# Straight-line code in place of two engine loops, in a kernel of token ranking, attention and spline layers

## The chip, the cores and the metric

One core of a Trainium2 chip runs the whole kernel. The time is in device microseconds (us) of that core, from the first to the last instruction of one launch; lower is better. The kernel is written instruction by instruction: each engine has its own program and its own sequencer, and engines meet only at semaphores.

## The reference

The input is x, 8 sequences of 750 tokens with 192 features, in float32.

```python
T = int(N * 0.7)                                   # 525 of 750 tokens are kept
xn = layernorm(x) * gamma + beta
idx = top_k(xn @ w + b, T)                         # sorted by score
h = x[idx]
q, k, v = split(layernorm(h) @ qkv_w.T + qkv_b)    # 12 heads of 16
rel = rel_pos_emb[clip(s - t, -16, 16) + 16]
attn = softmax((q @ k.T + q . rel) * 16 ** -0.5)
h = h + (attn @ v) @ out_w.T + out_b
h = h + spline(spline(layernorm(h), w1), w2)       # 192 -> 512 -> 192, 16 cubic B-spline bases each
```

## The kernel before, in words

There are three stages, one after the other, each a block of programs for TensorE (PE), VectorE (DVE), ScalarE (ACT), GpSimd (POOL) and SyncE (SP, which issues nearly all DMAs).

`select_and_prepare` ranks the tokens, scatters the rows in sorted order to DRAM and turns the spline weights into two-part float16 form.

`attention` does one batch per turn. A turn has 51 steps of scores (four tiles of 128 queries for six heads each, three packed steps for the 13 tail queries, and four tiles for the other six heads) and 62 items (the steps and the tails of keys). For each item TensorE makes scores (L754 to L759), VectorE finds their least value (L1019), ScalarE takes the exponential (L968), TensorE turns the result (L773), ScalarE and VectorE split it into a high and a low part (L986 and L993), and TensorE multiplies both by the values (L790, L792). This pipeline is three steps deep, with three banks of scores. `AT_STEP` hangs the projections of the next batch, the output projection of the last one and the scores of key tails onto given steps. SyncE meanwhile stores and reloads the skewed bands of relative scores, the stacked parts of queries and keys, the results of the last batch and the tokens of the next (L1127). The order on each engine is written out by hand in its `turn(b, more)`.

`spline_layers` does one unit of 384 tokens per turn, 11 units in all. A turn has six chunks of spline bases. ScalarE and VectorE make a chunk's bases (L1777 is the last product), and TensorE multiplies them with the first layer's weights for unit u (L1671 to L1673) and with the second layer's for unit u - 1 (L1692, L1694).

Two helpers run the turns. In `loop_batches` turn 0 and turn 7 are written out, and turns 1 to 6 are one `Fori` loop (L1209), which every engine runs for itself with its own register as counter. In `loop_units` turns 1 and 10 are written out and turns 2 to 9 are one loop (L1908). Nothing but the semaphores ties the engines' loops together. Semaphores are never reset at a turn's end, but for the one of GpSimd's own chain: `Count.at(b, k)` gives the value to wait for, `b * per + k + 1 + credit`. Where `b` is a Python number this is a constant. Inside a loop it is an expression over the counter register, which the sequencer works out ahead of the wait (`ALU_OP` and `FUSED_REGOPS` in the trace). DRAM addresses that depend on `b` or `u` are made in the same way.

`settle(eng)` adds one to a semaphore `stood` that nobody waits for. It stands between or behind register waits in helpers that all turns use, the written-out ones too.

```python
def settle(eng):
    eng.sem_inc(stood, 1)
...
        with eng.Fori(1, B - 1) as b:
            turn(b, True)
```

Of the kernel before, what the change touches and what calls it, by code (L numbers as in the profile page):

```python
# [14 lines left out]
B, N, D = 8, 750, 192  # L15
# [381 lines left out]
def attention(nc, sb, pb, sem, qkv_w, qkv_b, out_w, out_b, rel, sorted_dram, parts_dram, skew_dram, h2_dram,  # L397
# [136 lines left out]
    tables = sem("tables")  # L534
    stood = sem("stood")
    pool_chain = sem("pool_chain2")

    def settle(eng):

        eng.sem_inc(stood, 1)  # L540

# [77 lines left out]
    def pe_job(pe, kind, j, base, b, setup=False):  # L619
# [9 lines left out]
        else:  # L629
# [5 lines left out]
            if (kind, j) == ("D", 0):  # L635
                pe.wait_ge(shifts_ready, 1)
        if kind in "XA" and j == 2:
            settle(pe)
        if kind == "K":
# [257 lines left out]
    def norm_moments(dve, b, which):  # L897
        dve.wait_ge(stats_ready, norm_no(b, which))
        settle(dve)
        for i in range(NT):  # L900
            ins = nc.vector.bn_aggr(moments[:, which, i, :], stats[:, i, :])
        ins.then_inc(vsummed, 1)

    def norm_root(pool, chain, b, which):

        pool.wait_ge(vsummed, norm_no(b, which))
        settle(pool)
        chain(nc.gpsimd.tensor_scalar(var[:, :], moments[:, which, :, 1:2].rearrange("p i o -> p (i o)"), LN_EPS, None,
                                      ALU.add))
        chain(nc.gpsimd.tensor_tensor(rstd[:, :], var[:, :], mhalf[:, :], ALU.pow))  # L910
        chain(nc.gpsimd.tensor_tensor(nt_[:, :], rstd[:, :], rstd[:, :], ALU.mult))
        chain(nc.gpsimd.tensor_tensor(nt_[:, :], nt_[:, :], var[:, :], ALU.mult))
        chain(nc.gpsimd.tensor_scalar(nt_[:, :], nt_[:, :], -0.5, 1.5, ALU.mult, ALU.add))
        nc.gpsimd.tensor_tensor(rstd[:, :], rstd[:, :], nt_[:, :], ALU.mult).then_inc(rstd_ready, 1)

    def norm_scale(pool, b, which):
        src = ht if which == 0 else h2
        pool.wait_ge(rstd_ready, norm_no(b, which))
        settle(pool)
        for i in range(NT):  # L920
            ins = nc.gpsimd.tensor_scalar(xn[:, i, :], src[:, i, :], moments[:, which, i, 0:1], rstd[:, i:i + 1],
                                          ALU.subtract, ALU.mult)
        ins.then_inc(xn_ready, 1)
# [11 lines left out]
    def split_a(act, b, s):  # L935

        if s == Q:
            act.wait_ge(job_free, new_no(b, "QK", 3) + 1)
        else:
            act.wait_ge(keys_shifted.sem, keys_shifted.at(b, 1 if s == KLO else 3))  # L940
        if s == Q:
            for out in parts_out:
                act.wait_ge(out.sem, b * 16)
                settle(act)
        nc.scalar.activation(part(s, 0), whole(SRC[s]), ACT.Copy).then_inc(split1.sem, 1)
# [10 lines left out]
    def split_d(pool, b, s):  # L956
        pool.wait_ge(split3.sem, split3.at(b, s))
        settle(pool)
        nc.gpsimd.tensor_tensor(part(s, 2), whole(REST[s]), part(s, 1), ALU.subtract).then_inc(split4.sem, 1)
# [37 lines left out]
    def split_values(pool, chain, b, half):  # L997

        v = V[:, :, half * HALF:(half + 1) * HALF].rearrange("p j (h d) -> p j h d", d=HD)
        vs = [VS[:, :, half * NH2:(half + 1) * NH2, 1 + q * HD:1 + (q + 1) * HD] for q in range(3)]  # L1000
        pool.wait_ge(value_tail.sem, value_tail.at(b, 0))
        settle(pool)
        if not (isinstance(b, int) and b == 0):
            pool.wait_ge(weighed.sem, weighed.at(b - 1, ITEMS - 1 if half else TITEM))
        settle(pool)
        chain(nc.gpsimd.tensor_copy(vs[0], v))
        chain(nc.gpsimd.tensor_tensor(v, v, vs[0], ALU.subtract))
        chain(nc.gpsimd.tensor_copy(vs[1], v))
        nc.gpsimd.tensor_tensor(vs[2], v, vs[1], ALU.subtract).then_inc(values_split.sem, 1)
# [34 lines left out]
    def normalise(pool, chain, b, gi):  # L1044

        rows, heads = o_shape(gi)
        kind, a, i = GROUPS[gi]
        pool.wait_ge(o_read.sem, o_read.at(b, gi))
        if gi == 0:
            pool.wait_ge(job_free, job_no(b, "A", 2) + 1)  # L1050
        settle(pool)
        o = OR[0:rows, gi % 2, 0:heads, :]
        v = [o[:, :, 1 + q * HD:1 + (q + 1) * HD] for q in range(3)]
        c0 = a * HALF if kind == "M" else a * PACK * HD
        out = attn[0:rows, i, c0:c0 + heads * HD].rearrange("p (h d) -> p h d", d=HD)
        chain(nc.gpsimd.tensor_tensor(v[0], v[0], v[1], ALU.add))
        chain(nc.gpsimd.tensor_tensor(v[0], v[0], v[2], ALU.add))
        nc.gpsimd.tensor_tensor(out, v[0], bcast(rinv[0:rows, gi % 2, 0:heads], HD), ALU.mult)\
          .then_inc(normed.sem, 1)

    def spread(pool, b, zb):
# [4 lines left out]
        pool.wait_ge(u_out[zb % 2].sem, u_out[zb % 2].at(b, 16 * (zb // 2) - 1))  # L1066
        settle(pool)
        u = U[:, (zb % 2) * NH2:(zb % 2 + 1) * NH2, :]
# [5 lines left out]
    def spread_tails(pool, b):  # L1074

        pool.wait_ge(ut_out.sem, ut_out.at(b, -1))
        settle(pool)
        u = U[:, 2 * NH2:UT_, :]
# [4 lines left out]
    def store_rows(sp, b, zb):  # L1083
        sp.wait_ge(u_part.sem, u_part.at(b, zb))
        sp.wait_ge(u_ready.sem, u_ready.at(b, zb))
        settle(sp)
        z = z_in[zb % 2]
# [4 lines left out]
    def load_band(sp, b, zb):  # L1092

        u = u_out[zb % 2]
        sp.wait_ge(u.sem, u.at(b, 16 * (zb // 2) + 15))
        settle(sp)
        n = LAST[BAND[zb - 2]][0] - (0 if zb >= 2 else STEPS)
# [7 lines left out]
    def store_tail_rows(sp, b):  # L1105
        sp.wait_ge(ut_part.sem, ut_part.at(b, 0))
        sp.wait_ge(ut_ready.sem, ut_ready.at(b, 0))
        settle(sp)
        sp.wait_ge(zt_in.sem, zt_in.at(b, -1))
        sp.dma_start(skew_dram[:, 2 * NH2:UT_, 127:SKEW], U[:, 2 * NH2:UT_, :]).then_inc(ut_out.sem, 16)  # L1110

    def load_tail_band(sp, b):

        sp.wait_ge(ut_out.sem, ut_out.at(b, 15))
        settle(sp)
        if not (isinstance(b, int) and b == 0):
# [21 lines left out]
    def load_stack(sp, b, c, s):  # L1138

        if c == 0:  # L1140
            sp.wait_ge(parts_out[s].sem, parts_out[s].at(b, 15))
            settle(sp)
        for g, k in enumerate(COPIES[0 if s == Q else 1]):
# [3 lines left out]
    def store_results(sp, b):  # L1147
        sp.wait_ge(xn_ready, norm_no(b, 1))
        settle(sp)
        for t, dram in ((h2, h2_dram), (xn, x2_dram)):  # L1150
# [7 lines left out]
    def residual(pool, b):  # L1158

        pool.wait_ge(ht_in.sem, ht_in.at(b, 31))  # L1160
        pool.wait_ge(job_free, job_no(b, "O", 2) + 1)
        settle(pool)
        nc.gpsimd.tensor_tensor(hres[:, :, :], ht[:, :, :], bo[:, :].unsqueeze(1).broadcast_to([128, NT, D]),
                                ALU.add).then_inc(hres_ready.sem, 1)

    def shift_keys(pool, b, high):
# [3 lines left out]
        else:  # L1170
            pool.wait_ge(job_free, new_no(b, "QK", 7) + 1)
        settle(pool)
        for c in range(2):
# [4 lines left out]
    def repeat_tail_tokens(pool, b):  # L1178

        pool.wait_ge(job_free, new_no(b, "X", 2) + 1)  # L1180
        settle(pool)
        nc.gpsimd.tensor_copy(xTT[:, :, :, :], xT[:, :, KT:T].unsqueeze(2).broadcast_to([HALF, 2, NH2, TAIL]))\
          .then_inc(tail_tokens.sem, 1)

    def mask_tail_queries(pool, b):

        pool.wait_ge(job_free, new_no(b, "QK", 3) + 1)
        settle(pool)
        for c in range(2):
# [3 lines left out]
    def pack_tail_queries(pool, b):  # L1193
# [3 lines left out]
        if not (isinstance(b, int) and b == 0):  # L1197
            pool.wait_ge(scored.sem, scored.at(b - 1, TSTEP))
        settle(pool)
        for x in range(PACK):  # L1200
# [3 lines left out]
    def loop_batches(eng, turn, chain=None):  # L1204

        turn(0, True)
        if chain:
            chain.rewind()
        with eng.Fori(1, B - 1) as b:  # L1209
            turn(b, True)  # L1210
# [8 lines left out]
    with nc.Block() as block:  # L1219

        @block.sync
        def _(sp):
# [27 lines left out]
            def turn(b, more):  # L1250
# [7 lines left out]
                if more:  # L1258
                    sp.wait_ge(hres_ready.sem, hres_ready.at(b, 0))
                    sp.wait_ge(xn_ready, norm_no(b, 0))  # L1260
                    settle(sp)
                    load_tokens(sp, b + 1)
# [10 lines left out]
                if more:  # L1273
                    sp.wait_ge(scored.sem, scored.at(b, TSTEP))
                    settle(sp)
                    load_stack(sp, b + 1, 0, Q)
# [282 lines left out]
def spline_layers(nc, sb, pb, sem, h2_dram, x2_dram, w2_dram, p2_dram, W1S, w1_unscale, ident, out):  # L1559
# [49 lines left out]
    par_ready, limits = sem("par_ready"), sem("limits")  # L1609
    w2_in, p2_in, const3, stood = sem("w2_in"), sem("p2_in3"), sem("const3"), sem("stood3")  # L1610

# [23 lines left out]
    def slot(ch):  # L1635

        return {A: 0, BB: 1}[ch] if isinstance(ch, str) else ch % 2

    def settle(eng):

        eng.sem_inc(stood, 1)

# [216 lines left out]
    def pool_x(pool, u):  # L1859
        pool.wait_ge(x_in, 16 * (u + 1))  # L1860
        if not (isinstance(u, int) and u == 0):
            pool.wait_ge(xt_done, 2 * u)
        settle(pool)
        nc.gpsimd.tensor_copy(xb[:, :, :, :], x2l[:, :, 128:D].unsqueeze(3).broadcast_to([128, UT, 64, 2]))\
          .then_inc(xb_ready, 1)

    def pool_out(pool, u):

        pool.wait_ge(sum_ready, u + 1)
        settle(pool)  # L1870
        nc.gpsimd.tensor_tensor(low[:, :, :], low[:, :, :], p2row[:, :].unsqueeze(1).broadcast_to([128, UT, D]),  # L1871
                                ALU.mult).then_inc(scaled, 1)
        pool.wait_ge(scaled, u + 1)
        pool.wait_ge(h_in, 16 * (u + 1))
        settle(pool)
        nc.gpsimd.tensor_tensor(low[:, :, :], low[:, :, :], h2l[:, :, :], ALU.add).then_inc(out_ready, 1)
# [6 lines left out]
    def sp_x(sp, u):  # L1883
        if not (isinstance(u, int) and u == 0):
            sp.wait_ge(xb_ready, u)
            settle(sp)
            sp.wait_ge(xt_done, 2 * u)
# [17 lines left out]
    def loop_units(eng, turn):  # L1905

        turn(1)
        with eng.Fori(2, UNITS - 1) as u:  # L1908
            turn(u)
# [214 lines left out]
```

## Time and profile before

| what | value |
|---|---|
| time, median of 3 runs | 2484.36 us (2482.54 to 2485.44) |
| profiled execution, its own time | 2488.55 us |
| its span, first to last instruction | 2486.8 us |
| mean granted TensorE clock | 0.904 |
| busy: PE, DVE, ACT, POOL | 1955.8, 1969.6, 1509.4, 634.0 us |
| attention turns | about 331 to 1286 us of the span |
| spline stage | about 1290 us to the end |

The span is the time from the first to the last instruction of the one execution that was profiled. Busy times count an engine's own instructions; register operations, branches, semaphore and DMA-issuing instructions are the sequencer's and are not counted. An engine name with a q behind it (PEldq, DVEq, SPq) is that sequencer's.

### The profile page before, as it was taken

Reading aid. Unit: us, or ns where it says so; the run is one execution under the profiler, and the core shown is the slowest. Engines: PE = TensorE matmul, PEld = TensorE weight load, DVE = VectorE, ACT = ScalarE, POOL = GpSimd, SP = SyncE. Lnnn points to the kernel's source line nnn. Section 1 sums busy time; section 2 is a strip of 40 time slices with the busy share of each in tenths; the row PEclk is TensorE's granted clock in tenths of the full one; section 3 lists DMA queues with packets and bytes.
Section 4 is the critical chain, followed back from the end, with each engine's and each line's share of the span. In section 5 each row is a group of like instructions: output and inputs, shape, how many; then the busy total and the mean of one; then the engine's idle time right before and its main releaser. Section 6 shows DMA issues by size and latency. Waiting matters only on the chain. (4 is left out here: it accounts for less than half of the span.)

```text
span 2486.8 us, 47331 instructions
## 1 busy us (share of the span) xinstructions
PE 1955.8 (79%) x16840; PEld 1457.7 (59%) x16840; DVE 1969.6 (79%) x3270; ACT 1509.4 (61%) x2231; POOL 634.0 (25%) x914
## 2 busy tenths in 40 slices
PE   0311358897979797979874999999999999999977
PEld 0211347776767676767762565665666656666555
DVE  5986157786767676767865589989989899999997
ACT  3322246675757575757656567677677676776763
POOL 1234635544445454545411000000000100000000
PEclk9655689998989898989986999999999999999998
DMA  4255464655555555454603000000000000000000
GB/s 130 94 133 162 79 145 98 144 124 119 123 120 116 127 114 129 113 130 111 149 17 135 1 6 11 5 14 9 5 9 5 14 9 5 9 5 10 10 1 15
DMA packets 198426, 171.19 MB, mean 69 GB/s; under 512 B 23093, under 2 KB 194054, under 8 KB 197014
## 3 DMA queue, kind: packets, MB, share of 16 engines
q1 hardware_dynamic: 192097, 163.74, 27.7%
q0 software_dynamic: 4608, 4.66, 0.7%
q8 instruction: 106, 1.74, 0.3%
q14 instruction: 90, 0.74, 0.1%
q10 hardware_dynamic: 1525, 0.31, 0.1%
HBM read 98.26 MB, written 70.36 MB: 68 GB/s over the span
## 5 line engine op out<-in xcount | busy, mean ns | idle before, releaser
L1692 PE MATMUL L<-W2S,E 128*128 128x384 f16 x2112 | 538.5, 333 | 54.7 <-DVE E L1777 39.2
L1694 PE MATMUL L<-W2S,E 128*128 128x192 f16 x2112 | 525.5, 250 | 0.0
L1777 DVE TENSOR_TENSOR E<-E,SP 128x3072 f16<-128x3072 f16 x242 | 434.3, 1799 | 0.0
L993 DVE SCALAR_TENSOR_TENSOR PTL<-TB,PTH 128x512 f16<-128x512 f32 (+1 forms) x496 | 300.1, 611 | 138.8 <-ACT PTH L986 105.0
L968 ACT ACTIVATE P<-S,least 128x512 f32<-128x512 f32 x408 | 278.3, 682 | 149.1 <-DVE P L1019 113.6
L1671 PE MATMUL L<-E,W1S 128*128 128x384 f16 x1056 | 346.7, 328 | 13.3 <-DVE E L1777 12.1
L986 ACT ACTIVATE PTH<-TB 128x512 f16<-128x512 f32 (+1 forms) x496 | 265.9, 537 | 142.9 <-PE TB L773 130.6
L1672 PE MATMUL L<-E,W1S 128*128 128x384 f16 x1056 | 346.5, 328 | 0.0
L1673 PE MATMUL L<-E,W1S 128*128 128x384 f16 x1056 | 346.3, 328 | 0.0
L1692 PEld LDWEIGHTS L<-W2S,E 128*128 128x128 f16 x2112 | 210.0, 99 | 210.1 <-DVE E L1777 51.1
L1019 DVE TENSOR_SCALAR_CACHE_REDUCE P<-S,least_tail 128x512 f32<-128x512 f32 x408 | 301.6, 739 | 16.8 <-issue 16.4
L773 PE MATMUL TB<-ident,P 128*128 128x128 f32 x1632 | 275.9, 295 | 7.8 <-ACT P L968 7.4
L1850 ACT ACTIVATE SP<-BS 128x1536 f16<-128x1536 f32 x66 | 97.9, 1483 | 232.3 <-DVE BS L1734 232.3
L790 PE MATMUL O<-VS,PTH 128*128 128x49 bf16 x1536 | 134.6, 188 | 104.5 <-DVE PTL L993 82.8
L1694 PEld LDWEIGHTS L<-W2S,E 128*128 128x128 f16 x2112 | 210.2, 100 | 0.7
L773 PEld LDWEIGHTS TB<-ident,P 128*128 128x128 f32 x1632 | 186.1, 148 | 14.1 <-ACT P L968 8.3
L790 PEld LDWEIGHTS O<-VS,PTH 128*128 128x128 f16 x1536 | 106.8, 99 | 144.7 <-DVE PTL L993 113.1
L755 PE MATMUL S<-Z,ident 128*128 128x144 f32 (+2 forms) x816 | 185.2, 310 | 0.0
L1871 POOL TENSOR_TENSOR low<-low,p2row 128x576 f32<-128x576 f32 x11 | 16.9, 1538 | 620.4 <-DVE low L1791 620.4
L1746 DVE TENSOR_SCALAR E<-C 128x1536 f16<-128x1536 f16 x220 | 130.4, 610 | 51.1 <-PE L L1673 51.1
L755 PEld LDWEIGHTS S<-Z,ident 128*128 128x128 f32 x816 | 149.8, 204 | 12.5 <-issue 0.3
L1671 PEld LDWEIGHTS L<-E,W1S 128*128 128x128 f16 x1056 | 103.9, 98 | 84.9 <-issue 10.2
(265 smaller groups left out, 4139.7 us busy)
## 6 DMA issues: line engine op xcount, KB each, us to landing
skew_dram<-U SPq DMA_DIRECT2D x64, 480.0 KB, 5.1
Z<-skew_dram SPq DMA_DIRECT2D x64, 480.0 KB, 4.3
QKS<-parts_dram SPq DMA_DIRECT2D x288, 98.4 KB, 5.2
parts_dram<-XP SPq DMA_DIRECT2D x24, 590.6 KB, 4.7
ST<-in_L_ffn_w_dram SPq DMA_DIRECT2D x4, 1536.0 KB, 18.4
ST<-in_L_ffn_w_dram SPq DMA_DIRECT2D x2, 3072.0 KB, 17.4
w_dram<-W2S SPq DMA_DIRECT2D x2, 3072.0 KB, 13.8
W2S<-w_dram SPq DMA_DIRECT2D x2, 3072.0 KB, 13.8
```

The costliest lines, as they stand in the source:

```text
L755: last = nc.tensor.matmul(out[:, w0:w1], ident[:, :], Z[:, tile, w0 - t0 + REL:w1 - t0 + REL], start=False, stop=True)
L773: last = nc.tensor.transpose(turned_bank(k, 128, KT)[:, 128 * j:128 * (j + 1)], P[:, n % 3, 128 * j:128 * (j + 1)], ident[:, :])
L968: nc.scalar.activation(P[:, n % 3, :], S[:, slot(n):slot(n) + KT], ACT.Exp, bias=least[:, gi % 4, x:x + 1], scale=-1.0).then_inc(exped.sem, 1)
L986: nc.scalar.activation(PTH[0:rows, k % 2, 0:cols], turned_bank(k, rows, cols), ACT.Copy, scale=PSCALE)\
L993: nc.vector.scalar_tensor_tensor(PTL[0:rows, k % 2, 0:cols], turned_bank(k, rows, cols), PSCALE, PTH[0:rows, k % 2, 0:cols], ALU.mult, ALU ...
L1019: nc.vector.tensor_scalar(P[:, n % 3, :], S[:, slot(n):slot(n) + KT], least_tail[:, gi % 4, x:x + 1], 3.0e38, ALU.min, ALU.min, accum_out= ...
L1671: nc.tensor.matmul(o, W1S[:, kt, m, 0, :], E[:, e, 0, k, :], start=(kt == 0), stop=False)
L1672: nc.tensor.matmul(o, W1S[:, kt, m, 0, :], E[:, e, 1, k, :], start=False, stop=False)
L1673: last = nc.tensor.matmul(o, W1S[:, kt, m, 1, :], E[:, e, 0, k, :], start=False, stop=last_k)
L1692: nc.tensor.matmul(L2[:, o:o + 2 * D], E[:, m % 2, 0, k, t], w, start=(m == 0 and k == 0), stop=False)
L1694: last = nc.tensor.matmul(L2[:, o + D:o + 2 * D], E[:, m % 2, 1, k, t], W2S[:, :, m * CP + k, 0, :], start=False, stop=last_k)
L1777: nc.vector.tensor_tensor(out, at, by, ALU.mult).then_inc(basis_ready, 1)
```

## The change

Both helpers run all their turns in a Python loop, so every turn is written out as straight-line code in the program, and `b` and `u` are numbers everywhere: waits are on constants and addresses are fixed. `settle` and its semaphores are taken out of both stages. Order of instructions on each engine, tiles, buffers, semaphores that are waited for, and the arithmetic stay as they were. The removals of `settle` are alike; some of them:

```diff
@@ -1206,7 +1178,7 @@
         turn(0, True)
         if chain:
             chain.rewind()
-        with eng.Fori(1, B - 1) as b:
+        for b in range(1, B - 1):
             turn(b, True)
             if chain:
                 chain.rewind()
@@ -1905,7 +1867,7 @@
     def loop_units(eng, turn):
 
         turn(1)
-        with eng.Fori(2, UNITS - 1) as u:
+        for u in range(2, UNITS - 1):
             turn(u)
         turn(UNITS - 1)
...
-    def settle(eng):
-
-        eng.sem_inc(stood, 1)
...
-        if kind in "XA" and j == 2:
-            settle(pe)
...
     def norm_moments(dve, b, which):
         dve.wait_ge(stats_ready, norm_no(b, which))
-        settle(dve)
...
     def store_rows(sp, b, zb):
         sp.wait_ge(u_part.sem, u_part.at(b, zb))
         sp.wait_ge(u_ready.sem, u_ready.at(b, zb))
-        settle(sp)
...
     def pool_out(pool, u):
 
         pool.wait_ge(sum_ready, u + 1)
-        settle(pool)
```

## Rows read from the trace of the kernel before

**Rows 1.** Waits by engine: engine, line, waited for: us, times, longest.
```profile
DVE PTL L993 <- issue: 29.5, 5, 6.4
ACT P L968 <- issue: 29.4, 5, 6.4
PE O L790 <- issue: 20.2, 3, 7.4
```

**Rows 2.** Timeline, 564.0 to 571.6: start, us, engine, line, [idle before <-releaser].
```profile
564.50 0.69 DVE L993 SCALAR_TENSOR_TENSOR PTL<-TB,PTH 128x512 f16<-128x512 f32 x1 [0.21 <-ACT PTH L986]
570.07 0.69 ACT L968 ACTIVATE P<-S,least 128x512 f32<-128x512 f32 x1 [5.36 <-issue]
570.75 0.29 DVE L993 SCALAR_TENSOR_TENSOR PTL<-TB,PTH 78x128 f16<-78x128 f32 x1 [5.56 <-issue]
...
571.22 0.22 PE L790 MATMUL O<-VS,PTH 128*128 128x49 bf16 x1 [6.82 <-DVE PTL L993]
```

**Rows 3.** Line L1209: operation xcount: ns min/median/max, first and last start us.
```profile
L1209 PEldq COMPARE_BRANCH  x6: 79/6682/7373, 564.2 to 1190.8; - x6
...
L1209 DVEq COMPARE_BRANCH  x6: 59/72/72, 564.6 to 1191.2; - x6
```

**Rows 4.** Windows: A:B us, busy (xcount) of five engines, PEclk, DMA share, GB/s.
```profile
331.37:446.32 114.95, 98.55 (x1113) 84.51 (x1112) 89.32 (x245) 76.14 (x146) 57.13 (x83) 0.95 0.48 111
446.32:562.27 115.95, 101.03 (x1140) 86.69 (x1140) 91.31 (x251) 76.89 (x150) 61.65 (x96) 0.96 0.59 130
562.27:1188.87 626.60, 521.28 (x5696) 445.59 (x5696) 458.73 (x1251) 385.93 (x746) 308.15 (x480) 0.91 0.55 120
```

**Rows 5.** Windows, turns 1 and 2 in three parts each, cut at L1019 starts.
```profile
446.32:449.27 2.95, 2.06 (x27) 1.45 (x28) 2.82 (x8) 2.38 (x6) 0.00 (x0) 1.00 1.16 250
449.27:495.30 46.03, 37.29 (x393) 32.99 (x394) 33.95 (x105) 25.17 (x49) 28.62 (x50) 0.89 0.65 141
495.30:562.27 66.97, 61.69 (x724) 52.25 (x722) 54.53 (x140) 49.34 (x97) 33.03 (x47) 1.00 0.53 117
562.27:570.98 8.71, 2.00 (x25) 1.38 (x25) 2.94 (x8) 2.51 (x6) 0.00 (x0) 0.79 1.16 185
570.98:619.40 48.42, 39.57 (x391) 34.72 (x392) 34.37 (x105) 25.08 (x48) 27.59 (x49) 0.82 0.46 116
619.40:687.95 68.55, 63.28 (x726) 53.54 (x724) 54.52 (x140) 49.58 (x97) 34.05 (x48) 0.98 0.52 117
```

**Rows 6.** Windows, the same 25 steps of turn 0 and of turn 1.
```profile
385.84:444.61 58.77, 53.42 (x637) 45.82 (x636) 46.94 (x118) 42.97 (x84) 29.15 (x38) 1.00 0.53 114
501.60:560.56 58.96, 53.86 (x639) 46.04 (x638) 46.95 (x118) 42.92 (x84) 29.11 (x38) 1.00 0.53 116
```

**Rows 7.** Waits, 474 to 496 (turn 1).
```profile
DVE stats L894 <- DMA ht<-sorted_dram: 3.4, 1, 3.4
```

**Rows 8.** Windows of the spline stage: unit 1, units 2 to 8, unit 7, stretch of unit 2.
```profile
1448.45:1549.05 100.60, 95.65 (x678) 62.94 (x679) 95.04 (x76) 69.72 (x75) 7.54 (x3) 1.00 0.03 10
1549.05:2261.94 712.89, 678.29 (x4746) 446.40 (x4747) 664.47 (x526) 513.96 (x557) 35.27 (x21) 0.99 0.03 9
2059.21:2159.85 100.64, 95.58 (x679) 62.98 (x679) 94.81 (x76) 71.94 (x78) 8.91 (x3) 1.00 0.03 9
1594.80:1598.20 3.40, 3.26 (x14) 1.98 (x15) 3.40 (x4) 2.48 (x3) 0.00 (x0) 0.50 0.00 0
```

**Rows 9.** Line L1908: operation xcount: ns min/median/max, first and last start us.
```profile
L1908 PEldq COMPARE_BRANCH  x8: 76/208/232, 1602.9 to 2315.7; - x8
```

**Rows 10.** DMA queue that brings instructions, 446 to 562: packets, MB, share.
```profile
q8 instruction: 10, 0.16, 0.6%
```

**Rows 11.** The same and the other such queue, 1448 to 1549 (unit 1).
```profile
q8 instruction: 5, 0.08, 0.4%
q14 instruction: 2, 0.02, 0.1%
```

**Rows 12.** The same, 1549.05 to 2261.94 (units 2 to 8).
```profile
q8 instruction: 3, 0.05, 0.0%
```

More of the change, by code:

```diff
@@ L534, in attention @@
     tables = sem("tables")
-    stood = sem("stood")
     pool_chain = sem("pool_chain2")
-    def settle(eng):
-        eng.sem_inc(stood, 1)
     def tile_rows(i):
@@ L918, in norm_scale @@
         pool.wait_ge(rstd_ready, norm_no(b, which))
-        settle(pool)
         for i in range(NT):
@@ L943, in split_a @@
                 act.wait_ge(out.sem, b * 16)
-                settle(act)
         nc.scalar.activation(part(s, 0), whole(SRC[s]), ACT.Copy).then_inc(split1.sem, 1)
@@ L957, in split_d @@
         pool.wait_ge(split3.sem, split3.at(b, s))
-        settle(pool)
         nc.gpsimd.tensor_tensor(part(s, 2), whole(REST[s]), part(s, 1), ALU.subtract).then_inc(split4.sem, 1)
@@ L1001, in split_values @@
         pool.wait_ge(value_tail.sem, value_tail.at(b, 0))
-        settle(pool)
         if not (isinstance(b, int) and b == 0):
             pool.wait_ge(weighed.sem, weighed.at(b - 1, ITEMS - 1 if half else TITEM))
-        settle(pool)
         chain(nc.gpsimd.tensor_copy(vs[0], v))
@@ L1050, in normalise @@
             pool.wait_ge(job_free, job_no(b, "A", 2) + 1)
-        settle(pool)
         o = OR[0:rows, gi % 2, 0:heads, :]
@@ L1066, in spread @@
         pool.wait_ge(u_out[zb % 2].sem, u_out[zb % 2].at(b, 16 * (zb // 2) - 1))
-        settle(pool)
         u = U[:, (zb % 2) * NH2:(zb % 2 + 1) * NH2, :]
@@ L1076, in spread_tails @@
         pool.wait_ge(ut_out.sem, ut_out.at(b, -1))
-        settle(pool)
         u = U[:, 2 * NH2:UT_, :]
@@ L1095, in load_band @@
         sp.wait_ge(u.sem, u.at(b, 16 * (zb // 2) + 15))
-        settle(sp)
         n = LAST[BAND[zb - 2]][0] - (0 if zb >= 2 else STEPS)
@@ L1107, in store_tail_rows @@
         sp.wait_ge(ut_ready.sem, ut_ready.at(b, 0))
-        settle(sp)
         sp.wait_ge(zt_in.sem, zt_in.at(b, -1))
@@ L1114, in load_tail_band @@
         sp.wait_ge(ut_out.sem, ut_out.at(b, 15))
-        settle(sp)
         if not (isinstance(b, int) and b == 0):
@@ L1141, in load_stack @@
             sp.wait_ge(parts_out[s].sem, parts_out[s].at(b, 15))
-            settle(sp)
         for g, k in enumerate(COPIES[0 if s == Q else 1]):
@@ L1148, in store_results @@
         sp.wait_ge(xn_ready, norm_no(b, 1))
-        settle(sp)
         for t, dram in ((h2, h2_dram), (xn, x2_dram)):
@@ L1161, in residual @@
         pool.wait_ge(job_free, job_no(b, "O", 2) + 1)
-        settle(pool)
         nc.gpsimd.tensor_tensor(hres[:, :, :], ht[:, :, :], bo[:, :].unsqueeze(1).broadcast_to([128, NT, D]),
@@ L1171, in shift_keys @@
             pool.wait_ge(job_free, new_no(b, "QK", 7) + 1)
-        settle(pool)
         for c in range(2):
@@ L1180, in repeat_tail_tokens @@
         pool.wait_ge(job_free, new_no(b, "X", 2) + 1)
-        settle(pool)
         nc.gpsimd.tensor_copy(xTT[:, :, :, :], xT[:, :, KT:T].unsqueeze(2).broadcast_to([HALF, 2, NH2, TAIL]))\
@@ L1187, in mask_tail_queries @@
         pool.wait_ge(job_free, new_no(b, "QK", 3) + 1)
-        settle(pool)
         for c in range(2):
@@ L1198, in pack_tail_queries @@
             pool.wait_ge(scored.sem, scored.at(b - 1, TSTEP))
-        settle(pool)
         for x in range(PACK):
@@ L1260, in turn @@
                     sp.wait_ge(xn_ready, norm_no(b, 0))
-                    settle(sp)
                     load_tokens(sp, b + 1)
@@ L1274, in turn @@
                     sp.wait_ge(scored.sem, scored.at(b, TSTEP))
-                    settle(sp)
                     load_stack(sp, b + 1, 0, Q)
@@ L1609, in spline_layers @@
     par_ready, limits = sem("par_ready"), sem("limits")
-    w2_in, p2_in, const3, stood = sem("w2_in"), sem("p2_in3"), sem("const3"), sem("stood3")
+    w2_in, p2_in, const3 = sem("w2_in"), sem("p2_in3"), sem("const3")
     def no(u, ch):
@@ L1637, in slot @@
         return {A: 0, BB: 1}[ch] if isinstance(ch, str) else ch % 2
-    def settle(eng):
-        eng.sem_inc(stood, 1)
     def pe_x(pe, u, part):
@@ L1862, in pool_x @@
             pool.wait_ge(xt_done, 2 * u)
-        settle(pool)
         nc.gpsimd.tensor_copy(xb[:, :, :, :], x2l[:, :, 128:D].unsqueeze(3).broadcast_to([128, UT, 64, 2]))\
@@ L1869, in pool_out @@
         pool.wait_ge(sum_ready, u + 1)
-        settle(pool)
         nc.gpsimd.tensor_tensor(low[:, :, :], low[:, :, :], p2row[:, :].unsqueeze(1).broadcast_to([128, UT, D]),
@@ L1874, in pool_out @@
         pool.wait_ge(h_in, 16 * (u + 1))
-        settle(pool)
         nc.gpsimd.tensor_tensor(low[:, :, :], low[:, :, :], h2l[:, :, :], ALU.add).then_inc(out_ready, 1)
@@ L1885, in sp_x @@
             sp.wait_ge(xb_ready, u)
-            settle(sp)
             sp.wait_ge(xt_done, 2 * u)
```

## The prediction

> **What bounds the kernel now.** I read the windows by turn first, then the waits that end in "issue", then the timeline at one turn's end, then the line of the loop itself, then the instruction queues.
>
> In the attention no engine is full: in a turn of 115.95 us TensorE is busy 101.03, VectorE 91.31, ScalarE 76.89 [rows 4]. The three hand a step round in a ring, so a turn lasts as long as that ring and its stops. The windows are cut at the first L1019 of each turn. Turn 0 (straight code) takes 114.95 us and turn 1 takes 115.95. Turn 1 is the loop's first pass: it is entered by falling through, not by a branch. Turns 2 to 6 are each entered by the branch back, and together take 626.60, which is 125.32 each [rows 4]. The work is the same (about 1140 matmuls and 251 VectorE instructions a turn). So something costs 9.4 us in each turn behind a branch, and it is not the register code, which turn 1 has too.
>
> The waits name it: VectorE and ScalarE each stood 5 times with no semaphore open, 29.5 and 29.4 us together, and TensorE has 3 such waits of up to 7.4 [rows 1]. Five is the number of branches taken. In the timeline of the first one the reader sees VectorE and ScalarE stop together, at 565.2, and go on at 570.75 and 570.07, both released by "issue"; TensorE's next product comes at 571.22 [rows 2]. On TensorE's sequencer the branch itself lasts 6682 ns in the median, but 79 ns where it is not taken; VectorE's branch reads as 72 ns taken and 59 at least, and its hole comes right behind it [rows 3]. All engines stand at once, so nothing covers it.
>
> In the spline stage TensorE is busy 95.65 and VectorE 95.04 of 100.60 us; both set the pace [rows 8].
>
> **The attention, branches removed.** Turn 2 against turn 1, in three parts [rows 5]. The head, with the branch in it: 8.71 against 2.95, so 5.76 us of standing. The next part, up to the step where the next batch's projections begin: 48.42 against 46.03, 2.39 us; TensorE's granted clock is 0.82 there against 0.89, so more of it is spent at the lower level (1.2 GHz) after the engine stood. The rest: 68.55 against 66.97, 1.58 us, at 0.98 against 1.00. Sum 9.73. The five turns as a whole give 626.60 - 5 x 115.95 = 46.85 us [rows 4]. That is the first term.
>
> Is turn 1 a fair picture of an unlooped turn in the middle? It carries its own stops: without the hole, VectorE comes to the statistics of the next tokens before they have landed and waits 3.4 us for them [rows 7]. This is what is late next, and it is in the 115.95 already. Turn 1 follows a turn that had no hole, as turns 2 to 6 will after the change, and SyncE enters it behind the same stack of loads. So I take turn 1 for all of them. Bounds: turn 0's 114.95 from below (it lacks 27 matmuls and one reading of outputs, about a microsecond), and from above a turn that gives back the head alone.
>
> **The attention, register waits and settle.** Over the same 25 steps straight turn 0 takes 58.77 us and looped turn 1 58.96 [rows 6]: 0.19 us, with two fewer matmuls recorded. The sequencers do their arithmetic while the engine is in its last instruction. Six turns at 0.19 are 1.1 us. Bounds: nothing, and 6 x (115.95 - 114.95) = 6 us. `settle` is in turn 0 too, so no row shows its absence; it is a semaphore increment by a sequencer that is mostly merged with a wait, and I cost it at 0. It hides behind the instruction in execution, and if that cover were gone it would cost at most a branch's 72 ns [rows 3] at some 20 places on VectorE, ScalarE and TensorE in a turn's chain, 1.4 us a turn, 11 us in all. No row is near that, so I keep 0 to 2 us. SyncE and GpSimd lose address and wait arithmetic too, and wait for others in any case.
>
> **The spline stage.** Units 2 to 8 take 712.89, and seven times unit 1 would be 704.20 [rows 8]: 8.69 us more. The branch on TensorE is 208 ns in the median against 76 not taken [rows 9], and its engine stands some 0.25 us longer at that place in the matmul starts; seven taken branches are 1.75 us. The other 6.9 us are clock: in six of these seven units the granted clock is 0.5 for 3.4 us just after TensorE has waited for VectorE [rows 8], and the second-layer products there run at half pace, some 1.15 us a time. Unit 1 and unit 7 (100.64 us) have the same wait and kept the clock at 1.00 [rows 8]. The engine did the same ahead of it in all of them, so only the moment of the wait differs, and with shorter units that moment shifts; I can't say which way. I count 1.75 for branches and 1.25 for one such drop less: 3 us. Bounds: 1.75 less 2 drops more (-0.5), and all drops gone (1.75 + 6.9 + 2 further outside these units = 10.7).
>
> **What is added: instruction fetch.** Straight code has to be brought in. In the attention this is nothing new: turn 1 brought 10 packets of instructions for TensorE [rows 10] although it was reached in line. In the spline stage it is new: units 2 to 8 brought 3 packets together [rows 12], so TensorE's loop body stayed in place, while straight unit 1 brought 5 and 2 [rows 11]. Units 2 to 9 will bring about 8 x 5 = 40 and 16 more. Unit 1 with its fetches is the shortest unit of all, 100.60 us at clock 1.00 [rows 8], so I cost them at 0. If that cover were gone, one would cost up to what a taken branch costs in the attention, 5.76 us [rows 5].
>
> The Trainium skill has a rule that speaks against this change (Advanced Engine Details and Errata, section ISA Cache): the cache of instructions holds 32 KB, 128 KB on TensorE, in lines of 16 KB. From it follows that a loop that fits costs no fetch, and that unrolling it brings the fetches back; rows 11 and 12 agree with that for the spline stage. What it would make of the time is the fourth case below.
>
> **Sum.** 46.85 + 1.1 + 0 + 3.0 = 51.0 us off. Against the profiled execution's own 2488.55 (span 2486.8, 1.75 around it) that is 2437.6. The runs' median is 4.19 lower, and all terms are differences inside the program, so I take them off the median: 2484.36 - 51.0 = 2433.4 us, 2.1% less.
>
> **The rivals.**
>
> First: only the standing comes back. 5 x 5.76 = 28.8 and 1.75 from the spline: 2453.8. That is if the 2.39 and 1.58 us behind the hole stay, because the transfers (tokens, results of the last batch) set the pace of steps 14 to 21 and the clock drops there anyway. For it: turn 1 has that wait of 3.4 us and a clock of 0.89. Against it: turn 1 has it inside 115.95.
>
> Second: the holes aren't the branch's, or come back in line. Then the twelve taken branches give 12 x 0.2 = 2.4 us at most, 2482, within 0.2% of before. For it: VectorE's branch reads as only 72 ns [rows 3]. Against it: turn 1 has the same code and no hole.
>
> The Trainium skill's figure (Advanced Engine Details and Errata, section Control Flow Timing), some 108 ns for compare-and-branch, would give an estimate of 1.3 us for twelve, the same case; TensorE's 6682 ns differ from it and decide.
>
> Third: the spline's clock drops vanish and turns come out like turn 0: 46.85 + 6 + 10.7 = 63.5, 2420.8. Two lucks together, kept as the low end.
>
> Fourth, slower: fetch in line isn't ready in time in the spline stage. There are forty crossings on TensorE, and each that stalls costs up to 5.76. The point from which it decides is 51.0 / 40 = 1.3 us a crossing; at 5.76 it would be +230 - 51, so 2664. For it: these fetches aren't there now. Against it: units 1 and 10 are straight, and unit 1 is no slower; the attention's straight turns cross ten times a turn without an "issue" wait.
>
> **How the numbers follow.** Forecast with its own range 2424 to 2443: 0.78. First rival: 0.12. Second: 0.04. Third: 0.03. Fourth: 0.03. About 0.2%, 5 us, is what a measurement of this kernel can tell. Faster: 0.93, same: 0.04 (the second), slower: 0.03 (the fourth). The range takes in the third and the first rival: 2421 to 2456.
>
> **What would show each step.** Turns cut at the first L1019 of each should all read 115 to 116 us, with no "issue" wait at L993, L968 or L790; a hole left at a turn's start speaks for the second rival. The middle part of each turn should keep turn 1's 46 us and the 3.4 us wait for the tokens; 48 speaks for the first. Same-step windows of late turns should be 58.8 rather than 59.0. Spline units should read 100.4 or, with a clock drop, 101.6; a unit over 103 with "issue" waits on TensorE speaks for the fourth. The instruction queues should show 5 and 2 packets in every unit. The prediction is wrong if the whole comes out over 2456, and right for a wrong reason if the attention gives 30 and the spline 20.

## The result, and the profile after

The changed kernel takes 2439.16 us (median of 4 runs, 2436.76 to 2443.35) against 2483.45 for the kernel before on the same occasions (4 runs, 2479.16 to 2485.44): ratio 0.9821, 95% interval 0.9809 to 0.9833. That is 44.3 us less; 51.0 were forecast. Its profiled execution took 2439.8 us, its span is 2438.0 against 2486.8.

The attention first. The windows of the changed kernel, cut as in [rows 4]: turn 0, turn 1, turns 2 to 6 together, and then turn 2 in the three parts of [rows 5], of which the first held the hole.

```profile
326.39:442.37 115.98, 102.01 (x1113) 87.48 (x1112) 89.35 (x245) 76.23 (x146) 57.31 (x83) 0.92 0.49 111
442.37:558.41 116.04, 101.20 (x1140) 86.73 (x1140) 91.07 (x252) 76.98 (x150) 61.89 (x96) 0.96 0.60 129
558.41:1138.97 580.56, 505.53 (x5695) 432.63 (x5696) 456.06 (x1251) 386.01 (x746) 309.87 (x480) 0.95 0.59 129
558.41:561.37 2.96, 2.06 (x27) 1.45 (x28) 2.83 (x9) 2.39 (x6) 0.00 (x0) 1.00 1.20 234
561.37:607.92 46.55, 37.64 (x396) 33.34 (x397) 33.93 (x106) 25.52 (x50) 29.68 (x52) 0.89 0.64 138
607.92:674.78 66.86, 61.34 (x721) 51.92 (x719) 54.21 (x140) 49.04 (x97) 32.25 (x45) 1.00 0.53 119
```

Turns 2 to 6 take 580.56 us, 116.11 each, where they took 125.32. VectorE's instructions are as many and its busy time is within 1%; only the time between them went. The head of turn 2 is 2.96 us, as turn 1's was before, in place of 8.71. The middle part is 46.55 us at a granted clock of 0.89, where it was 48.42 at 0.82, and the rest 66.86, where it was 68.55.

The timeline at that head, to be laid beside [rows 2] (L981 was L993, L956 was L968, L783 was L790):

```profile
560.56 0.89 DVE L981 SCALAR_TENSOR_TENSOR PTL<-TB,PTH 128x512 f16<-128x512 f32 x2
560.73 0.67 ACT L956 ACTIVATE P<-S,least 128x512 f32<-128x512 f32 x1
561.31 0.20 PE L783 MATMUL O<-VS,PTH 128*128 128x49 bf16 x1 [0.85 <-DVE PTL L981]
561.37 0.74 DVE L1005 TENSOR_SCALAR_CACHE_REDUCE P<-S,least_tail 128x512 f32<-128x512 f32 x1
```

Where three engines stood over 5 us, TensorE now waits 0.85 us for the low part. In the waits of VectorE none ends in "issue" any more but the one of 17.0 us at the stage's start, at L1005.

The spline stage went the other way. Windows of the changed kernel: unit 1, unit 2, unit 4, units 5 to 8, then seven microseconds of unit 4, and the stretch from the start of unit 1's second layer to unit 10's.

```profile
1396.85:1497.19 100.34, 95.64 (x678) 62.99 (x679) 94.97 (x76) 69.45 (x75) 3.75 (x3) 1.00 0.03 10
1497.19:1598.65 101.46, 97.14 (x678) 63.94 (x679) 94.81 (x76) 74.50 (x82) 3.75 (x3) 0.98 0.03 10
1700.14:1802.59 102.45, 98.13 (x679) 64.42 (x680) 94.82 (x76) 74.17 (x82) 3.75 (x3) 0.97 0.03 10
1802.59:2212.22 409.63, 392.36 (x2712) 257.81 (x2713) 379.26 (x301) 292.79 (x317) 15.03 (x12) 0.97 0.03 10
1744.60:1751.40 6.80, 5.42 (x23) 3.45 (x24) 6.80 (x6) 5.88 (x6) 0.00 (x0) 0.50 0.01 2
1396.85:2314.29 917.44, 878.16 (x6099) 577.15 (x6100) 853.50 (x676) 657.05 (x710) 33.32 (x26) 0.97 0.03 9
```

The same nine units before:

```profile
1448.45:2363.21 914.76, 870.68 (x6099) 572.99 (x6100) 854.22 (x676) 656.32 (x709) 45.83 (x26) 0.99 0.03 9
```

A unit with the full clock is 100.34 us, a quarter of a microsecond under [rows 8]'s unit 1. But from unit 4 on each takes 102.4 (the last of them, unit 9, 102.1), because the stretch at 0.5 has grown from 3.4 us to 6.8. Nine units together are 2.7 us longer.

The account of the two profiled executions, in the order of time: up to the first turn -5.0 us (code that did not change), turns 0 to 6 from 857.50 to 812.58, -44.9; the last turn, from 94.2 to 93.0 up to its last L1019, -1.2; the way to the spline stage -0.5; units 1 to 9 +2.7; the rest +0.1. Sum -48.8, as the spans have it. The first of these is scatter: over the fourteen profiles of the kernels in this study the first turn begins between 325.8 and 333.8 us.

### The profile page after: what moved, and what is told of

Same layout as the page of the kernel before. It is cut to its first block and busy times, and to the rows that moved or that the text cites. A ratio compares the mean times of both kernels' runs of the same rounds, so it can differ in the third digit from the quotient of the medians.

```text
span 2438.0 us, 43720 instructions
## 1 busy us (share of the span) xinstructions
PE 1945.8 (80%) x16840; PEld 1448.2 (59%) x16840; DVE 1966.1 (81%) x3270; ACT 1509.5 (62%) x2231; POOL 623.5 (26%) x914
## 5 line engine op out<-in xcount | busy, mean ns | idle before, releaser
L1658 PE MATMUL L<-W2S,E 128*128 128x384 f16 x2112 | 544.7, 335 | 55.0 <-DVE E L1743 39.0
L981 DVE SCALAR_TENSOR_TENSOR PTL<-TB,PTH 128x512 f16<-128x512 f32 (+1 forms) x496 | 299.7, 612 | 104.3 <-ACT PTH L974 98.4
L956 ACT ACTIVATE P<-S,least 128x512 f32<-128x512 f32 x408 | 278.1, 682 | 126.8 <-DVE P L1005 124.5
L1005 DVE TENSOR_SCALAR_CACHE_REDUCE P<-S,least_tail 128x512 f32<-128x512 f32 x408 | 301.7, 739 | 17.4 <-issue 17.0
L766 PE MATMUL TB<-ident,P 128*128 128x128 f32 x1632 | 269.0, 289 | 9.5 <-ACT P L956 9.5
L783 PE MATMUL O<-VS,PTH 128*128 128x49 bf16 x1536 | 133.8, 187 | 82.4 <-DVE PTL L981 80.1
L783 PEld LDWEIGHTS O<-VS,PTH 128*128 128x128 f16 x1536 | 105.8, 98 | 125.3 <-DVE PTL L981 109.7
## 6 DMA issues: line engine op xcount, KB each, us to landing
ST<-in_L_ffn_w_dram SPq DMA_DIRECT2D x4, 1536.0 KB, 18.2
```

Of the source, the lines that this page charges most:

```text
L766: last = nc.tensor.transpose(turned_bank(k, 128, KT)[:, 128 * j:128 * (j + 1)], P[:, n % 3, 128 * j:128 * (j + 1)], ident[:, :])
L956: nc.scalar.activation(P[:, n % 3, :], S[:, slot(n):slot(n) + KT], ACT.Exp, bias=least[:, gi % 4, x:x + 1], scale=-1.0).then_inc(exped.sem, 1)
L981: nc.vector.scalar_tensor_tensor(PTL[0:rows, k % 2, 0:cols], turned_bank(k, rows, cols), PSCALE, PTH[0:rows, k % 2, 0:cols], ALU.mult, ALU ...
L1005: nc.vector.tensor_scalar(P[:, n % 3, :], S[:, slot(n):slot(n) + KT], least_tail[:, gi % 4, x:x + 1], 3.0e38, ALU.min, ALU.min, accum_out= ...
L1658: nc.tensor.matmul(L2[:, o:o + 2 * D], E[:, m % 2, 0, k, t], w, start=(m == 0 and k == 0), stop=False)
```

## The experiments

The kernels below ran in three groups, each beside the kernel before on the same chip. Ratios are to that kernel's runs.

**One loop at a time.** The kernel before with one edit each:

```diff
-        with eng.Fori(1, B - 1) as b:
+        for b in range(1, B - 1):
```

> Only the attention's loop is written out; the spline stage keeps its loop, and settle stays. Theory (each taken branch back in the attention costs 9.4 us, the hole and what follows it; nothing else does): turns of 116.1 us each, 46 us off, 2437 us; a little under the changed kernel if the spline loop is the faster form, as its profile suggests. Rival (only the standing of 5.8 us a branch comes from the branch, the rest from settle or register waits, which this kernel's straight turns keep in part): 2453 us.

Measured (`e1_attention_only`): 2444.37 us, ratio 0.9835 (0.9809 to 0.9862), 41.9 us off where 46 were expected. Its seven turns:

```profile
329.05:1144.16 815.11, 703.50 (x7947) 603.29 (x7947) 638.76 (x1746) 538.22 (x1040) 427.56 (x659) 0.96 0.58 127
```

The attention's loop alone gives all but a little of the gain, so the rival of 2453 falls. It is not under the changed kernel, as I had thought it might be.

```diff
-        with eng.Fori(2, UNITS - 1) as u:
+        for u in range(2, UNITS - 1):
```

> Only the spline loop is written out; the attention keeps its loop. Theory (a branch costs TensorE 0.25 to 0.45 us a unit there, and the clock drops decide the sign): between 3 us less and 4 us more than before, 2480 to 2487 us; units without a drop 100.2, with a short one 101.4, with a double one 102.4 us. Rival (instruction fetch in line stalls TensorE): units over 103 us with issue waits, 2490 us or more.

Measured (`e2_spline_only`): 2488.27 us, ratio 1.0009 (0.9992 to 1.0026): no difference that can be told. Two of its units:

```profile
1552.66:1652.84 100.18, 95.64 (x678) 63.07 (x679) 94.80 (x76) 71.95 (x78) 3.53 (x3) 1.00 0.03 10
...
2159.88:2262.35 102.47, 98.16 (x678) 64.51 (x679) 94.80 (x76) 73.15 (x80) 3.53 (x3) 0.97 0.03 10
```

One execution of straight code has units of 100.2, 101.4 and 102.5 us. None of TensorE's matmuls in the stage waits for issue, so fetching in line costs it nothing that the profile shows; the clock makes the difference.

**Settle kept.** The kernel before with both edits.

> Both loops written out as in the change, but every settle stays in. Theory (settle is worth nothing, as sequencers do it while the engine works): as the changed kernel, 2436 to 2442 us, turns of 116.1 us. Rival (settle costs on the chain of a step): up to 11 us more than the changed kernel, turns of 117 us and more.

Measured (`e3_settle_kept`): 2445.44 us, ratio 0.9841 (0.9809 to 0.9873). Its seven turns took 815.1 us, as long as those of `e1_attention_only`, and 2.5 us longer than in the changed kernel. So the pair was run again, side by side on one chip:

> The changed kernel once more, on one chip with the next two, for what settle and the fill are worth. Theory: 0.982 of before, turns of 116.1 us.

> The change with every settle kept, beside the changed kernel. The profiles so far read 116.4 us a turn with settle and 116.1 without, and the spread is at steps 14 to 16, where VectorE waits for the tokens. Theory (settle delays SyncE's and GpSimd's hand-overs a little, and these set the tokens' landing): 1 to 4 us slower than the changed kernel. Rival (the difference is the scatter of the token load): equal within 1 us.

Measured: 2444.27 us and 0.9830 (0.9815 to 0.9846) without settle, 2445.88 and 0.9829 (0.9815 to 0.9844) with it. The timed runs don't tell them apart. The profiles hint at a difference. Turns 0 to 6 of `r1_changed` and of `r2_settle_kept`, and VectorE's wait for the tokens in each:

```profile
329.05:1140.99 811.94, 711.18 (x7947) 609.87 (x7946) 636.62 (x1745) 539.22 (x1040) 429.17 (x659) 0.95 0.59 127
DVE stats L887 <- DMA ht<-sorted_dram: 18.2, 6, 3.8
```

```profile
332.28:1148.22 815.94, 709.56 (x7947) 608.23 (x7946) 639.10 (x1745) 538.54 (x1040) 427.55 (x659) 0.95 0.59 126
DVE stats L894 <- DMA ht<-sorted_dram: 23.6, 6, 5.7
```

Three profiles of straight code with settle read 815.1, 815.1 and 815.9 us; five without it, and with the statistics at their old step, read 812.6, 811.9, 811.8, 809.2 and 808.6 (the changed kernel's two and the three with fill below). The two sets don't touch; their means differ by 4.5 us, 0.65 a turn. That is an indication and no more: four looped kernels with one and the same attention read from 852.4 to 861.0 us, a wider scatter than this difference. The wait for the tokens points the same way: VectorE spends 22.0 to 23.6 us in it with settle, and 10.8 to 18.2 without. In turn 1 of the kernel before, 61 of settle's 68 increments are on GpSimd and SyncE, so a later hand-over to the token load would fit. That it is these increments was not tried.

**What makes a branch dear.** Two turns in one pass of the attention's loop:

```diff
-        with eng.Fori(1, B - 1) as b:
-            turn(b, True)
-            if chain:
-                chain.rewind()
+        with eng.Fori(0, (B - 2) // 2) as k:
+            for half in range(2):
+                turn(k * 2 + (1 + half), True)
+                if chain:
+                    chain.rewind()
```

> The kernel before, but each pass of the attention's loop does two turns (three passes, two taken branches in place of five). Theory (a taken branch costs 9.4 us because the code at its target has to be brought in again, whatever the length of the body): three branches fewer, 28 us off, 2455 us against 2483; holes at the heads of turns 3 and 5 alone. Rival (the hole belongs to the end of a turn, not to the branch): holes at every turn still, 2483 us.

Measured (`e5_two_turns_a_pass`): 2455.79 us, ratio 0.9883 (0.9853 to 0.9913). The branch, and turns 2 to 6:

```profile
L1209 PEldq COMPARE_BRANCH  x3: 83/4891/6317, 681.8 to 1162.0; - x3
```

```profile
562.92:679.84 116.92, 100.06 (x1140) 85.89 (x1140) 91.18 (x251) 76.84 (x150) 61.72 (x96) 0.96 0.60 129
679.84:803.02 123.18, 102.61 (x1140) 87.60 (x1140) 91.73 (x251) 77.24 (x150) 61.78 (x96) 0.93 0.55 122
803.02:918.77 115.75, 101.30 (x1139) 86.87 (x1140) 91.35 (x251) 76.75 (x150) 61.64 (x96) 0.96 0.60 130
918.77:1043.34 124.57, 102.25 (x1140) 87.46 (x1140) 91.74 (x251) 77.18 (x150) 61.65 (x96) 0.92 0.55 122
1043.34:1159.98 116.64, 100.84 (x1139) 86.55 (x1140) 91.27 (x251) 76.84 (x150) 61.78 (x96) 0.96 0.60 130
```

Only the turns behind a taken branch, 3 and 5, are long. Turns 2, 4 and 6 have the same register code and are short. The hole is the branch's. The two that are left cost 7.4 us each against the turns between them, less than with one turn a pass: TensorE's two taken branches last 4.89 and 6.32 us here, and 6.20 to 7.37 in the kernel before. Why is open.

Then the spline loop with two units in a pass, on all engines but SyncE. Its code per unit is the same; only the body is twice as long.

```diff
+        if pair:
+            with eng.Fori(1, (UNITS - 1) // 2) as k:
+                for half in range(2):
+                    turn(k * 2 + half)
+        else:
             with eng.Fori(2, UNITS - 1) as u:
                 turn(u)
```

> The kernel before, but each pass of the spline loop does two units on all engines but SyncE (four passes, three taken branches in place of seven). TensorE's loop body doubles to some 2700 instructions, and in the kernel before it brought none of its single body in again. Theory (the branch is dear only where the body is too long to stay, so that its start has to be fetched): TensorE now stands some 5 us at the heads of units 4, 6 and 8, where DMA is idle, its instruction queue shows 5 packets a unit, and the kernel is 10 to 18 us slower than before, 2494 to 2502 us. Rival (a branch costs what it costs by its stage, and the attention's 5.8 us come from the transfers under way there): branches of 0.25 to 0.5 us still, 2481 to 2485 us.

Measured (`e6_two_units_a_pass`): 2500.14 us, ratio 1.0067 (1.0040 to 1.0093): slower, with four branches fewer. Line L1909 (the loop), TensorE's waits at the first layer, and the queue that brings its instructions, in units 2 to 8:

```profile
L1909 PEldq COMPARE_BRANCH  x4: 83/3418/3921, 1704.0 to 2332.1; - x4
...
PE L L1671 <- issue: 12.5, 3, 4.6
...
q8 instruction: 45, 0.74, 0.4%
```

The three taken branches last 3.34 to 3.92 us. Against [rows 9] the median went from 208 ns to 3418, against [rows 12] the packets from 3 to 45. The units behind a taken branch take 107.7 to 109.7 us and the others 100.4 to 101.7; what goes beyond the standing of 3.9 to 4.6 us is the clock, which around each of these places is at its lower level for 10 to 14 us in all. A branch back is cheap where its body stays with the sequencer and dear where it does not. In the attention the instructions are brought in every turn, in either form: the same queue has 55 packets in turns 2 to 6 before and 47 in the changed kernel. There straight code doesn't save the fetch, it saves standing for it. The stage plays a part too, which I had not separated: 3.4 us here, where DMA is nearly idle, and 6.7 in the attention [rows 3], where the transfers take half of the engines' time. That the fetch queues behind them there is likely and was not tried by itself.

**The clock in the spline stage.** Eighteen matmuls more in the wait of each unit, on the changed kernel and on the kernel before. Their results go to a bank of the first layer that is free then and is overwritten unread.

```diff
+            if m == MC - 1 and g == 2:
+                for _ in range(FILL):
+                    nc.tensor.matmul(L1[0][:, 0:UN], W1S[:, 0, 0, 0, :],
+                                     W1S[:, 0, 0:3, 0, :], start=True, stop=True)
             pe.wait_ge(basis_ready, group0(u, m) + g + 1)
```

> The changed kernel with 18 more matmuls of 384 columns on TensorE in each unit's wait of 3.5 us ahead of group 2 of the last second-layer chunk; their results are overwritten unread. Theory (the clock falls because the engine stands there, and the double drop costs 2.2 us a unit): 18 x 0.164 = 2.95 us of work fits into the wait, the granted clock stays at 1.00 in the units, they take 100.2 us instead of 102.4, and the whole is some 20 us shorter, 2419 us. Rival (the clock falls for another reason, or the wait is no idle time that can be filled): units as long as before or longer by what the fill sticks out, 2439 us or more.

Measured (`e4_fill`): 2430.16 us, ratio 0.9769 (0.9742 to 0.9795), and again beside the changed kernel:

> The changed kernel with the 18 fill matmuls a unit, beside it. Theory (units of 100.17 us in place of up to 102.4): 12 to 18 us faster than the changed kernel, 0.975 to 0.977 of before.

Measured (`r3_fill`): 2430.95 us, ratio 0.9776 (0.9759 to 0.9793), against 0.9830 for the changed kernel there: 13.3 us less. Unit 1, and units 2 to 9 of `e4_fill`:

```profile
1402.48:1502.81 100.33, 98.57 (x697) 64.71 (x698) 94.95 (x76) 69.46 (x75) 3.75 (x3) 1.00 0.03 10
1502.81:2303.93 801.12, 788.20 (x5565) 517.74 (x5566) 758.37 (x601) 585.35 (x632) 35.05 (x23) 1.00 0.03 9
```

The granted clock is 1.00 throughout and a unit takes 100.14 us. The units came out as expected, the whole did not: units 1 to 9 are 16.0 us shorter than in the changed kernel, not 20, as only six had the double drop, and the last pass is 2.4 us longer (below). More work on the engine that sets the pace makes the kernel faster, since it lies in a wait and keeps the clock up.

> The kernel before with both loops kept, and 18 fill matmuls in the wait of 3.5 us in each unit. Theory (the short drops of the clock, 1.2 us in eight or nine of ten units, are the loop's other 7 us in the spline stage, and the wait causes them): units of 100.6 us, 10 us off, 2474 us, and less is won than the 12 us between the changed kernel with and without the fill. Rival (the drops come with something else that the loop does): units of 102 us, 2483 us.

Measured (`e7_fill_looped`): 2477.2 us, ratio 0.9978 (0.9965 to 0.9991). Its units 2 to 8:

```profile
1542.77:2248.80 706.03, 690.14 (x4873) 452.93 (x4873) 665.16 (x526) 512.75 (x555) 24.34 (x21) 1.00 0.03 9
```

100.86 us a unit in the loop against 100.14 in straight code, both at full clock: the loop's own price in the spline stage, branch and register code together, is 0.7 us a unit, and the clock's drops were the rest of [rows 8]. In the profiles it won 7 us (a stage of 1136.3 us from the first matmul of the first layer, before 1143.3), less than the 10 expected.

**Two that did not help.** With the fill, the statistics of the next tokens two steps later on VectorE:

```diff
-                        if n == 13:
+                        if n == 15:
                             norm_stats(dve, b + 1, 0)
-                        if n == 14:
+                        if n == 16:
                             norm_moments(dve, b + 1, 0)
```

> The changed kernel with the 18 fill matmuls, and the statistics of the next batch's tokens on VectorE two steps later (steps 15 and 16 in place of 13 and 14). Theory (the 3.4 us wait for the tokens is what is late next after the holes, but the results' way through DRAM sets step 20 right behind it): the wait goes, a turn ends at most 2 us sooner, 114 to 116 us, the whole 2418 to 2430 us. Rival (the later statistics hold up the next batch's projections at step 18): turns of 117 us and more, above 2435 us.

Measured (`e8_fill_late_stats`): 2433.83 us, ratio 0.9794 (0.9766 to 0.9822), not told apart from the fill alone. The wait for the tokens is all but gone, and in the profile the turns are longer, 822.75 us for seven against 808.6 to 811.8 with the old step and the fill:

```profile
DVE rinv L1026 <- PE O L791: 38.0, 8, 6.3
...
DVE stats L887 <- DMA ht<-sorted_dram: 1.2, 1, 1.2
```

```profile
325.79:1148.54 822.75, 708.54 (x7947) 603.31 (x7946) 634.97 (x1746) 540.03 (x1040) 428.86 (x659) 0.94 0.56 125
```

VectorE now waits 38.0 us for TensorE's products. In the other straight kernels that wait is 4.5 to 8.1, and 19.4 in one profile of the changed kernel. That the products stand behind the projections of tokens that are normalised later is the likely reason, but was not tried. The rival of that expectation was right on the turns (117.5 us in the mean), not on the whole.

> The same fill, and 60 such matmuls more (9.8 us) in the wait of 12.7 us ahead of the last unit's second layer, in place of that unit's 18. Theory (the clock is at 0.5 when the last second-layer pass starts, because TensorE stood): it starts at 1.00, and 1 to 3 us come off the last 50 us. Rival (VectorE's bases set the pace of the last pass): no difference from the fill alone.

Measured (`e9_fill_tail`): 2436.35 us, ratio 0.9801 (0.9788 to 0.9815), 5.4 us slower than the fill alone.

```profile
2367.52 12.09 PE L1653 MATMUL L<-W1S 128*128 128x384 f16 x60 [13.03 <-DVE low L1762]
```

I had misread the wait. The 13.0 us ahead of the last unit's second layer end with the sums of unit 9 (`sum_ready`), and the fill stood behind that wait instead of in it, so it came on top. The last pass then ran at the full clock: 46.95 us, against 52.25 with the fill alone, where the last unit's 18 matmuls meet no wait, and 49.8 in the changed kernel.

## Why the prediction was right, and where it was off

The time lies in the range, the direction was forecast, and the first step, that a taken branch stops all engines and that nothing covers it, was borne out by turns 2 to 6, by `e1_attention_only` and by `e5_two_turns_a_pass`. One reading of [rows 2] was loose: by the waits there ScalarE stopped at 564.7 and VectorE at 565.2, not together. Three of the sum's terms were mis-sized.

*The branches in the attention* (46.85 us forecast). Over the profiles, seven turns take 856.8 us in looped kernels (857.5, 861.0, 856.4, 852.4) and 815.4 in straight ones with settle: 41.4 us, 8.3 for each taken branch rather than 9.4. By the parts of [rows 5], in the mean of turns 2 to 6 of the same kernels, the head gives 5.9 us (5.76 forecast), the middle part 1.1 (2.39 forecast) and the rest 1.4 (1.58 forecast). So the standing was sized rightly, though it goes from 4.0 to 7.1 us between one branch and the next, and the part behind it was not. Turn 1 of one profile stood for all straight turns. Its middle part took 46.03 us; in straight turns with settle that part takes from 44.4 to 48.5, as the wait for the tokens falls.

*Register waits and settle* (1.1 forecast). Comparing turns 0 and 1 [rows 6] could show register waits alone, since settle stands in both, and the 0.19 us a turn did not come. From the start of the third part in [rows 5] to the end of [rows 6]'s 25 steps, turn 1 takes 65.26 us in the looped kernels, 65.34 to 65.37 in straight ones with settle and 65.44 to 65.55 in straight ones without. I costed settle at nothing because a sequencer does it while its engine works, and bounded it by some 20 places on VectorE, ScalarE and TensorE; only 7 of its 68 places in turn 1 are there. What the profiles show for it, 4.5 us in seven turns, lies in the middle part, with the wait for the tokens, and is within their scatter. That the attention came out near the forecast, 41.4 + 4.5 = 45.9 against 47.95, is partly luck: the first term was too large, and what fills the gap was not in the sum.

*The spline stage* (3.0 forecast, -2.7 measured) is the term that failed, with the wrong sign. The branch's part was there and larger than thought, 0.7 us a unit. But "one such drop less" was a guess at a size taken from 3.4 us stretches. I had bounded it by two drops more of the same kind, at -0.5, and not seen that a stretch could double: 6.8 us, 1.0 us more in each of six units. All five profiles with the straight spline stage and no fill have runs of units of 102.4 us, three to seven long, and none of the looped ones with one unit a pass has any. Four of the five stay there to unit 9; the low stretches are then 102.4 us apart, just as the units are. In `e3_settle_kept` the run breaks off after three. Why the wait, of 3.5 us in every case, gives one stretch in a unit of the loop and two in straight code stays open.

*Instruction fetch* (0 forecast) held: 37 and 10 packets in units 2 to 8, where 5 and 2 a unit were expected, and no wait on them.

*What is late next* held: VectorE still waits up to 3.8 us for the tokens, and moving its statistics only moved the wait.

The rival in which only the standing returns needed 2453.8; the attention alone is 9 us under it and the changed kernel 15. It was right in part, since less than forecast came back behind the standing. The rival in which the hole isn't the branch's falls with `e5_two_turns_a_pass`. The slower one, by which the fetches that straight code brings to the spline stage would stall TensorE, falls with `e2_spline_only`, though what it feared is real when a loop's body grows: `e6_two_units_a_pass` is that loss.

TensorE's doubled body in `e6_two_units_a_pass` bears on a rule of the Trainium skill (Runtime: NRT & Kernel Launch, section Instruction fetch mechanics), by which a taken branch whose target isn't in the sequencer's current window of instructions has it fetched by DMA before it goes on. The same section gives TensorE's instruction memory as 2048 instructions. If all of that memory is taken as the window, which is my reading, a spline body of some 1400 instructions stays and one of 2700 does not; the trace agrees, with 208 ns and 3418 ns for the branch.

## What to carry to other kernels

Look at the instructions behind each branch back: a hole on all engines at once that ends in "issue" is paid in full in every pass, and straight code or more turns in a pass take it away, while lengthening a body that has stayed with its sequencer brings it in. When a loop goes, measure what the new rhythm does to TensorE's clock in every stage; a wait of a few microseconds that returns in each unit can be filled with matmuls that nobody reads, if they lie wholly inside it. Before filling or moving a wait, read which semaphore ends it.

## What the runs showed that was not expected

- The clock drop comes in two sizes after the same wait of 3.5 us: 3.4 us at half clock (a unit of 101.46) and 6.8 us (102.4). Eighteen matmuls, 3 us, in the wait remove both.
- A taken branch of TensorE whose body has to be fetched costs 3.4 us with DMA nearly idle and 6.7 us amid the attention's transfers, both in the median.
- Without the increments of a semaphore that nobody waits for, a turn is 0.65 us shorter in the mean of the profiles; their scatter is as large, and no timed pair resolves it.
- The best version is the changed kernel with the fill: 2430.2 and 2431.0 us in two groups, 0.977 and 0.978 of the kernel before.
